# Two memsets and one small weight product change their place in a Mamba and mixture-of-experts kernel

### What does this kernel compute?

```python
xn = _layernorm(x)
# _L0_attn_ref, the Mamba part: w = ln1(xn) goes through the in-projection
xc = silu(causal_conv(xBC, conv_w, 4 taps) + conv_b)     # x_conv, B_proj, C_proj
dt = softplus(dt_proj + dt_bias);  A = -exp(A_log)
def step(h, inp):                                        # over 256 tokens
    dA = exp(A * dt_t)
    h = dA * h + dt_t * x_t * B_t
    y = einsum(h, C_t) + D_param * x_t
y = rmsnorm(y * silu(z)) @ out_proj_w.T
x1 = xn + y;  s = x1 + (silu(gate) * up) @ mlp_out_w.T   # gate, up of rmsnorm(x1)
# _L0_ffn_ref: 8 experts, the best 2 of a sigmoid, and a shared expert
g = silu(shared(xn) + 2.5 * sum(topk_w * expert(xn)))
return x + s * g
```

### What was edited?

VectorE's product for `w_dt` moves from between two taps of unit 1 to just ahead of `weigh_x(0)`. The memset of `ones` (read by `sum_squares` late in the kernel) and that of the first column of `decay_t` (read by the stores in `decays`) go from VectorE to the head of GpSimd's list. The sizes, the waits and all other instructions stay.

```diff
             def normalise():
                 made(dve.memset(power[:, 0:3], -0.5), "power_ready")
                 made(dve.memset(power[:, 3:4], 0.5), "power_ready")
-                made(dve.memset(ones[:], 1.0), "ones_ready")
...
                 made(ins, "v_ready")
-                made(dve.memset(decay_t[:, 0, 0:1], 0.0), "first_zeroed")
...
             tap(0, 1)
             tap(0, 2)
             tap(1, 1)
-            prefix_weight()
             tap(1, 2)
             tap("bc", 1)
             best()
...
             tap(3, 2)
             tap("bc", 3)
+            prefix_weight()
             weigh_x(0)
             expert_hidden(0)
...
+            def constants():
+                made(pool.memset(ones[:], 1.0), "ones_ready")
+                made(pool.memset(decay_t[:, 0, 0:1], 0.0), "first_zeroed")
...
+            constants()
             rstd()
             own_weights()
             split_xr()
```

### What did one profiled run look like?

How to read it: one execution, slowest core, us unless ns; L and a number is a source line. 1 busy time by engine, 2 the same in 40 slices (tenths; PEclk the granted TensorE clock), 3 DMA queues, 4 the chain that set the end, 5 groups by cost and what they waited for, 6 DMA issues and landing times.

```text
span 84.3 us, 1571 instructions; the slowest of 8 cores (82.6 to 84.3 us)
## 1 busy us (share of the span) xinstructions
PE 78.8 (93%) x496; PEld 64.1 (76%) x496; DVE 57.3 (68%) x139; ACT 55.8 (66%) x127; POOL 49.5 (59%) x48
## 2 busy tenths in 40 slices
PE   6998999999899999989999999999999999999930
PEld 2336989869786999876868998688888988887920
DVE  0274647389992796796999979969345499446440
ACT  2323369499989969596986990499968199515300
POOL 0067539600068908498987997988990200999500
PEclk9999999999999999999999999999999999999999
DMA  1869999999999998999999999999971000000002
GB/s 23 194 190 272 305 341 298 323 345 351 317 323 290 350 191 179 224 288 429 386 330 308 326 341 320 346 325 334 342 303 58 0 0 8 0 0 0 0 4 62
DMA packets 4408, 19.02 MB, mean 226 GB/s; under 512 B 496, under 2 KB 1456, under 8 KB 3248
## 3 DMA queue, kind: packets, MB, share of 16 engines
q1 hardware_dynamic: 3872, 18.57, 70.4%
q10 hardware_dynamic: 528, 0.35, 1.3%
HBM read 18.75 MB, written 0.16 MB: 224 GB/s over the span
## 4 chain that ended last, share of the span: by engine, by line
PE 51%; DMA 31%; ACT 4%; DVE 4%; issue 3%; SPq 2%; ACTq 0%; DVEq 0%
DMA m<-decay_rows 14%; DMA wx_sb<-in_wx 10%; PE bank L1119 9%; PE bank L1176 8%; DMA decay_rows<-decay_t 8%; PE bank L1194 7%; PE bank L1157 5%; PE bank L1211 4%; PE bank L1147 3%; PE bank L1230 2%; PE bank L1131 2%; PE bank L1214 2%; PE bank L1108 2%; ACT acc L709 2%; DVE acc L367 2%
## 5 line engine op out<-in xcount | busy, mean ns | idle before, releaser
L367 DVE SCALAR_TENSOR_TENSOR acc<-bank,pack_b,acc 128x255 f32<-128x255 f32 (+2 forms) x36 | 14.8, 472 | 1.4 <-ACT acc L709 1.4
L966 POOL TENSOR_TENSOR acc<-acc,last_tap 128x506 f32<-128x506 f32 x6 | 7.6, 1265 | 10.9 <-DVE acc L367 10.8
L1119 PE MATMUL bank<-wgu_sb,xr 128*128 128x352 f32 x40 | 13.0, 467 | 0.5 <-DVE acc L367 0.5
L971 POOL TENSOR_TENSOR m<-m,s_own 128x512 f32<-128x512 f32 x8 | 10.1, 1280 | 2.0 <-DVE m L383 2.0
L1119 PEld LDWEIGHTS bank<-wgu_sb,xr 128*128 128x128 f32 x40 | 7.3, 190 | 4.2 <-DVE acc L367 0.7
L383 DVE TENSOR_TENSOR_SCAN m<-m,bank 128x512 f32<-128x512 f32 x8 | 9.6, 1209 | 1.3 <-DMA m<-decay_rows 1.3
L956 POOL TENSOR_TENSOR wx_lo<-wx_sb,wx_hi 128x256 fp32r<-128x256 f32 (+1 forms) x8 | 8.0, 1012 | 2.7 <-ACT wx_hi L791 2.6
L709 ACT ACTIVATE acc<-bank,pack_b 128x256 f32<-128x256 f32 x16 | 8.9, 567 | 0.7 <-POOL acc L966 0.7
L1176 PE MATMUL bank<-wo_sb,cp 128*128 128x256 f32 x32 | 7.8, 382 | 0.0
L1108 PE MATMUL bank<-xrT,wz_sb 128*128 128x128 f32 x64 | 7.6, 275 | 0.0
L1108 PEld LDWEIGHTS bank<-xrT,wz_sb 128*128 128x128 f32 x64 | 7.5, 192 | 0.2
(11 more groups left out here) (152 smaller groups left out, 179.9 us busy)
## 6 DMA issues: line engine op xcount, KB each, us to landing
wgu_sb<-in_wgu SPq DMA_DIRECT2D x5, 704.0 KB, 15.7
wz_sb<-in_wz SPq DMA_DIRECT2D x2, 1024.0 KB, 16.7
m<-decay_rows SPq DMA_DIRECT2D x2, 1024.0 KB, 14.4
wo_sb<-in_wo SPq DMA_DIRECT2D x2, 1024.0 KB, 21.5
mi_sb<-in_mi SPq DMA_DIRECT2D x2, 1024.0 KB, 24.2
wd_sb<-in_wd SPq DMA_DIRECT2D x1, 1792.0 KB, 28.5
wx_sb<-in_wx SPq DMA_DIRECT2D x3, 512.0 KB, 9.2
cp<-decay_rows SPq DMA_DIRECT2D x2, 512.0 KB, 13.1
```

The source lines that it names most:

```text
L367: ins = dve.scalar_tensor_tensor(a, pb[:, jj * SEQ:jj * SEQ + SEQ - s], conv_w[:, tile, TAPS - 1 - s:TAPS - s], a, ALU.mult, ALU.add)
L966: made(pool.tensor_tensor(place, place, last_tap_place(unit)[:, :, TAPS - 1:SEQ], ALU.add), "last_tap_ready")
L971: made(pool.tensor_tensor(m[:, d, :, :], m[:, d, :, :], s_own[:].unsqueeze(1).to_broadcast([P, 4, P]), ALU.mult), "m_ready")
L1119: ins = pe.matmul(pb[:, 0:BLK], xnT[:, k, :], w[:, gu, k, :], start=(k == 0), stop=(k == KH - 1))
```

### How long did it take before?

| | before |
|---|---|
| median of 3 runs | 85.58 us (85.34 to 85.73) |
| profiled execution | 86.05 us |
| its span, slowest core (core 3) | 84.3 us |
| spans of the 8 cores | 82.6 to 84.3 us |
| busy PE / VectorE / ScalarE / GpSimd | 93% / 68% / 66% / 59% |
| granted TensorE clock, core 3 | 1.000 |

### Did it help?

The edit saved 0.66% of the run time.

The changed kernel took 85.42 us against 85.75 us for the kernel before in the same comparison, medians of 22 runs each. The ratio is 0.9934 with a 95% interval of 0.9906 to 0.9963, so by the ratio the change takes about 0.57 us (0.66% of 85.75) off the time; by the two medians it is 0.33 us.

A forecast was written before the change was run, and what follows sets the result against it. TensorE, 93% busy, was taken to bound the kernel. The gain was 0 where the decays' transfer binds and 0.4 us where not; 0.2 us was taken off 85.58, giving 85.4 us, range 85.0 to 85.8.

The forecast's parts named there:

- VectorE's idling and TensorE's wait before unit 4: Unit 1's taps: with the product moved, later taps start some 1.7 us sooner and TensorE's 0.41 us wait vanishes.
- The price of that wait: TensorE before unit 4's projection: gain counted as the 0.41 us of waiting, about 0.4 us where the transfer doesn't bind.
- The product at its new place: VectorE ahead of weigh_x(0): 0.25 us of work falls into a 2.06 us wait for transposes and costs nothing.
- The memsets: Two memsets off VectorE's list: under 0.1 us each, one perhaps giving the dt chain a few hundredths.
- On the slowest core this gain is given back: First scan still waits for the decays' transfer; TensorE's wait before expert block 3 grows from 0.55 to about 0.95 us.
- The way to the other side: Shifted ScalarE and GpSimd meetings make unit 5's taps or split weights about 0.3 us later: 85.9 us; slower had 0.13.
- within 0.5%: Whole kernel: time changes by no more than 0.5% either way, chance 0.59.

### Why was the prediction right about TensorE's wait and short on the size?

**The main cause.** The kernel became faster, by 0.57 us by the ratio (0.9934, interval 0.9906 to 0.9963) and by 0.33 us by the medians of all runs, above all since VectorE no longer stood 1.51 us in the middle of its taps waiting for the prefix's decays. With those taps done sooner, a PSUM bank and later inputs came free in time, and TensorE's order became 0.58 to 1.04 us shorter, 0.83 us in the mean of the eight cores (core 3: from the z block to unit 5's projection 9.18 us before and 8.17 us after). A second part, 0.37 us on every core, comes with the memsets and lies ahead of VectorE's very last step. The late landing of the broadcast decays took about half a microsecond of the two back on the slowest core.

**VectorE's idling and TensorE's wait before unit 4: right.** The prediction said that the product, moved behind the taps, would give them a lead and that TensorE's wait before unit 4's projection would vanish. Both happened on all eight cores. With the move alone and the memsets left on VectorE, on a core that didn't wait for the decays at its first scan, TensorE reached unit 4, the first transposes and expert block 3 at the same times as with the full change, to 0.01 us.

**The price of that wait: the term that was mis-sized.** The sum took 0.41 us, the idle time that the profile gives ahead of the matmul. The distance between the starts on either side of it shrank by 0.66 us (in the mean of the cores by 0.56 us, with 0.31 us of idle time). The profile's note says that ends of matmuls are modelled and that they are pipelined: the z block's modelled end overlaps the following start by 0.24 us when nothing is waited for (18.78 + 3.73 = 22.51 against a start at 22.27), and that overlap is lost too. The Trainium skill, page "Perfetto Trace Analysis", section "Tensor Engine Instruction (MATMUL, LD_WEIGHTS)", says likewise that the end time of a TensorE record is an estimate and not an observation; this case agrees, with 0.66 us where the records left 0.41 us open.

**Three small holds that were not in the sum at all.** Between unit 4's and unit 5's projections another 0.35 us went away on core 3, 0.08 to 0.37 us on the eight cores. On core 3 these are 0.07 us from unit 4 to expert block 0, 0.11 us over that block, and 0.17 us between the transposes and unit 5, none of them shown as a wait in its timeline. The last fits GpSimd: it adds unit 3's last tap before it splits unit 5's weights, and that tap came sooner too (its split of two units began at 25.46 us and not at 26.80 us). The other two weren't traced to a cause.

**The product at its new place: right, for another length.** It was to take 0.25 us inside a wait of 2.06 us. It took 1.09 us and still ended 1.29 us before it was needed.

**The memsets: put at nearly nothing, and worth 0.37 us of every core's span.** The prediction priced them by their own length, under 0.1 us each, with a few hundredths for the chain of dt. That chain took 2.41 us on core 3 both before and after, from the first bias add to dt (8.83 to 11.24 us, 8.59 to 11.00 us). But VectorE's last products started 0.90 to 0.92 us after TensorE's last two matmuls on all eight cores of each of four kernels with the memsets on VectorE, and 0.52 to 0.54 us after them on all eight cores of each of four kernels with the memsets on GpSimd. The profile puts the difference down to no wait, and its cause stays open. In the time it can't be told apart: the memsets alone gave a ratio of 0.9998 (0.9966 to 1.0030), the move alone 0.9975 (0.9927 to 1.0024), both together 0.9934, and how the time divides between them isn't shown.

**"On the slowest core this gain is given back": half of it.** This step made no change the likeliest outcome. Its mechanism came true: on the three cores that waited longest for the decays after the change, TensorE waited 0.42, 0.80 and 1.06 us before expert block 3, where the prediction had 0.95 us. But it failed in two ways. First, it took the one profiled execution's slowest core for the rule. There the first scan waited 1.26 us for the decays; but with 0.7 MB less to load ahead of them, so that no core waited for them, the kernel before was no faster (ratio 0.999, interval 0.9962 to 1.0018). So in most runs of the kernel before it wasn't the landing that set the slowest core's time, and there the gain counts. Second, the landing became a limit only once that order was shorter: two cores waited for it before and five after, and the three with the longest waits (0.96, 1.50 and 1.73 us) were the three slowest. With the smaller load the change was worth 1.05 us on the slowest core's span (83.87 to 82.82 us), with the full load 0.56 us (83.94 to 83.38 us). So what was given back is about half a microsecond of one, the last step's 0.37 us included in both, and not all of it. The Trainium skill, page "DMA: Bandwidth & Descriptors", section "Issuing engines are not separate DMA queues", says that transfers started by ScalarE, SyncE or GpSimd all run on the same 16 DMA engines and interleave. No run here tells that from a plain order, as SyncE starts all these loads; what one shows is that a 0.7 MB load put between the two tables delayed the second one, which was then waited for 3.1 us, and the kernel before took 1.9% longer.

**The way to the other side: it did not come.** The prediction feared that unit 5's taps or its split weights would come later. GpSimd's split began 1.34 us sooner on core 3 (25.46 us, not 26.80 us) and unit 5's taps on VectorE 2.44 us sooner (34.00 us, not 36.44 us; 1.26 us of that are the wait for the decays, which core 3 had before and not after).

**The time.** The forecast was 85.4 us, 0.2 us under the time before, with "within 0.5%" likeliest. The median came to 85.42 us, but in that comparison the kernel before took 85.75 us and not 85.58 us. So that the two figures agree is partly luck: the gain was 0.57 us by the ratio, nearly three times the one named, and over the 0.5% that had been given a chance of 0.28.

### What carries over to other kernels?

An instruction that waits in the middle of an engine's list delays everything behind it; put it next to its first reader, into a wait that is there anyway. Price a removed wait by the distance between the starts before and after it in the order of the engine that is held up, with the small holds that follow, and not by the idle time alone. Then follow the change to the last instruction, stage by stage: here 0.37 us turned up where nothing had been changed, and comparing the kernels with each half of the change showed which half it came with. On several cores look at more than the slowest one of one execution: count on how many cores a transfer is the last to arrive, and ask on how many it will be once everything else comes sooner.

### What did the hardware show that was not expected?

The same 128x32 product took 0.25 us at its old place, where GpSimd was idle, and 1.08 to 1.09 us at its new one on all eight cores. It ends each time 0.04 to 0.06 us after GpSimd's addition of unit 3's last tap (core 3: 24.25 + 1.26 = 25.51 us, the product 24.48 + 1.09 = 25.57 us). The timeline of GpSimd on core 3 after the change:

```profile
24.25 1.26 POOL L964 TENSOR_TENSOR acc<-acc,last_tap 128x506 f32<-128x506 f32 x1 [1.61 <-DVE acc L367]
25.46 2.54 POOL L954 TENSOR_TENSOR wx_lo<-wx_sb,wx_hi 128x512 fp32r<-128x512 f32 x2
```

The taps of VectorE beside it, which read one operand from PSUM, keep their length. The Trainium skill, page "SBUF — State Buffer", section "Who interferes with whom", says that VectorE and GpSimd share one pair of ports and that it is locked and not split; the ends here agree with that, though no run took the addition away to prove it. A short operation of two SBUF tensors can so take four times its length; here it lay in a wait and cost nothing.

The other surprise is the last step: with two memsets fewer in the first 10 us of VectorE's list, its last products started 0.37 us sooner after TensorE's last matmuls, on every core, some 70 us later. No run here shows why.
